# Time mix of a six-stage kernel: blocks taken one at a time, new instruction lists, and the first two blocks' normalisation begun inside the FFN stage ahead

## What was changed

- In the last block of the first FFN stage, the engines now also do the entry of the time mix: VectorE the small vectors, the diagonal matrices and the statistics of blocks 0 and 1, GpSimd their roots, ScalarE the rows of block 0 at unit U-2 and those of block 1 after the block's last step.
- The six splits of weights move to earlier slots.
- `x2` and `z2` are turned into the block's own banks of k and v, no longer into the two "grown" banks, which now serve the grow matmuls alone; the output is turned into the third grown bank.
- Inside the time mix, blocks enter one by one, and all lists stand in a new order. Some steps are cut in two (taking in y and z, the shifted rows for k and r, the factors and the Tanh threshold), and the small GpSimd chains have one or two steps fewer.

```diff
-    SPLIT_SLOTS = {(2, 6): 0, (2, 7): 1, (3, 5): 2, (3, 6): 3, (3, 7): 4, (3, 8): 5}
+    SPLIT_SLOTS = {(2, 5): 0, (2, 6): 1, (2, 7): 2, (3, 0): 3, (3, 3): 4, (3, 5): 5}
...
+                    if entry and (n, p) == (BLOCKS - 1, U - 2):
+                        next_tokens(0)
                 take_out(n)
+
+            def next_tokens(m):
+                act.wait_ge(c["r_rs"].sem, c["r_rs"].at(m + 1))
+                apply_norms(nc, x, entry, m).then_inc(c["r_tok"].sem, 1)
...
+            if entry:
+                next_tokens(1)
...
+            def next_stage(p):
...
+                if p == 1:
+                    prepare_vectors(nc, dve, c, entry["vec"])
+                if p == 2:
+                    prepare_mixing(nc, dve, c, entry["vec"], consts, entry, entry["weights"])
+                if p in (3, 4):
+                    m = p - 3
+                    take_stats(nc, x, entry, m).then_inc(c["r_st"].sem, 1)
+                    dve.wait_ge(c["r_st"].sem, c["r_st"].at(m + 1))
+                    take_moments(nc, entry, m).then_inc(c["r_mom"].sem, 1)
...
+                    if entry and n == BLOCKS - 1 and p in (U - 4, U - 3):
+                        scale_norms(nc, pool, c, consts, entry, p - (U - 4))
...
+def apply_norms(nc, x, entry, m):
+    for dst, scale, bias in (("ytok", 2, 5), ("ztok", 3, 6)):
+        for j in range(BT):
+            r = entry["rs"][:, m]
+            last = nc.scalar.activation(entry[dst][m % 2][:, j], x[:, m * BT + j], ACT.Identity, bias=r[:, bias, j:j + 1],
+                                        scale=r[:, scale, j:j + 1])
+    return last
...
                 if m >= 2:
-                    pe.wait_ge(c["r_g"].sem, c["r_g"].at(m - 1))
-                    pe.wait_ge(c["r_y"].sem, c["r_y"].at(m - 1))
+                    pe.wait_ge(c["r_tok2"].sem, c["r_tok2"].at(m - 1))
+                    pe.wait_ge(c["r_zf2"].sem, c["r_zf2"].at(m - 1))
...
                 pe.wait_ge(c["r_x2"].sem, c["r_x2"].at(m + 1))
-                if m >= 2:
-                    pe.wait_ge(c["r_kx"].sem, c["r_kx"].at(2 * GROWN))
+                pe.wait_ge(c["r_g"].sem, c["r_g"].at(m + 1))
...
-                    last = pe.transpose(grown[h][:, bass.ts(j, P)], x2[h][:, b, 1 + s * P:1 + (s + 1) * P], ident[:])
+                    last = pe.transpose(key_bank(m)[:, bass.ts(j, P)], x2[h][:, b, 1 + s * P:1 + (s + 1) * P], ident[:])
...
-                    last = pe.transpose(grown[2 - 2 * h][:, bass.ts(j, P)], z2tok[h][:, j], ident[:])
+                    last = pe.transpose(val_bank(m)[:, bass.ts(j, P)], z2tok[h][:, j], ident[:])
...
-                    part = mixed[4][:, bass.ts(j, P)]
+                    part = grown[2][:, bass.ts(j, P)]
```

More of the change, by code:

```diff
@@ L108, in __init__, with ffn_stream @@
         self.units, self.shared = weights.units, weights.shared
-def ffn_stream(nc, tag, counts, spare, sb, ps, x, xt, consts, kinds, gate_dram, norm, loads=(), splits=(), out_dram=None):
+def ffn_stream(nc, tag, counts, spare, sb, ps, x, xt, consts, kinds, gate_dram, norm, loads=(), splits=(), out_dram=None, entry=None):
     splits = split_jobs(splits)
@@ L473, in body @@
                         measure(n + 3)
+                    if entry and n == BLOCKS - 1:
+                        next_stage(p)
+            def next_stage(p):
[8 more added lines that the diff above has]
+                    take_moments(nc, entry, m).then_inc(c["r_mom"].sem, 1)
             measure(0)
@@ L604, in ffn_stream, with take_stats, take_moments, scale_norms @@
     c["raw_lo"].base += len(splits)
-def rwkv_phase(nc, counts, spare, sb, ps, x, xt, consts, w, v):
+def take_stats(nc, x, entry, m):
+    for j in range(m * BT, m * BT + BT):
+        last = nc.vector.bn_stats(entry["stats"][:, j], x[:, j])
+    return last
+def take_moments(nc, entry, m):
+    for j in range(m * BT, m * BT + BT):
+        last = nc.vector.bn_aggr(entry["mom"][:, j], entry["stats"][:, j])
+    return last
+def scale_norms(nc, pool, c, consts, entry, m):
+    G = nc.gpsimd
+    some = slice(BT * m, BT * (m + 1))
+    r, mean, var = entry["rs"][:, m], entry["mom"][:, some, 0], entry["mom"][:, some, 1]
+    pool.wait_ge(c["r_mom"].sem, c["r_mom"].at(m + 1))
+    G.tensor_scalar(r[:, 0], var, LN_EPS, None, ALU.add)
+    G.tensor_scalar(r[:, 1], var, 1.0 + LN_EPS, LN_EPS * LN_EPS, ALU.mult, ALU.add)
+    G.tensor_scalar(r[:, 4], mean, -1.0, None, ALU.mult).then_inc(c["r_c1"].sem, 1)
+    pool.wait_ge(c["r_c1"].sem, c["r_c1"].at(2 * m + 1))
+    G.tensor_tensor(r[:, 2:4].rearrange("p a b -> p (a b)"), r[:, 0:2].rearrange("p a b -> p (a b)"),
+                    consts["minus_half"][:, 0:2 * BT], ALU.pow).then_inc(c["r_c1"].sem, 1)
+    pool.wait_ge(c["r_c1"].sem, c["r_c1"].at(2 * m + 2))
+    G.tensor_tensor(r[:, 5:7], r[:, 2:4], r[:, 4:5].broadcast_to([P, 2, BT]), ALU.mult).then_inc(c["r_rs"].sem, 1)
@@ new lines, in apply_norms, with prepare_vectors @@
+def apply_norms(nc, x, entry, m):
[4 more added lines that the diff above has]
+                                        scale=r[:, scale, j:j + 1])
+    return last
+def prepare_vectors(nc, dve, c, v):
+    V = nc.vector
+    dve.wait_ge(c["rw_raw"].sem, c["rw_raw"].at(v["landed"]))
+    for dst, src in (("omk", "tmk"), ("omv", "tmv"), ("omr", "tmr"), ("omck", "cmk"), ("omcr", "cmr")):
+        last = V.tensor_scalar(v[dst], v[src], -1.0, 1.0, ALU.mult, ALU.add)
+    last.then_inc(c["r_om"].sem, 1)
+    V.tensor_tensor(v["nuwh"], v["u"], v["w"], ALU.add).then_inc(c["r_uw"].sem, 1)
+    dve.wait_ge(c["r_uw"].sem, c["r_uw"].at(1))
+    V.tensor_scalar(v["nuwh"], v["nuwh"], -0.5, None, ALU.mult).then_inc(c["r_vec"].sem, 1)
@@ new lines, in prepare_mixing, with rwkv_phase @@
+def prepare_mixing(nc, dve, c, v, consts, entry, w):
+    V = nc.vector
+    dve.wait_ge(c["r_om"].sem, c["r_om"].at(1))
+    for q, om in enumerate(("omk", "omv", "omr")):
+        V.tensor_scalar(entry["diag"][:, q], consts["ident"][:], v[om], None, ALU.mult)
+    V.tensor_scalar(entry["half_ident"][:], consts["ident"][:], 0.5, None, ALU.mult)
+    V.tensor_tensor(w["tm"][:], w["tm"][:], w["tmrow"][:], ALU.mult).then_inc(c["r_prep"].sem, 1)
+def rwkv_phase(nc, counts, spare, sb, ps, x, xt, consts, w, v, entry):
@@ L625, in tiles @@
             return [one(f"{name}{h}", shape, dt) for h in range(2)]
[L627 to L631, removed]
+        stats1, mom1, rs1, ytok, ztok, diag, half_ident = (entry[n] for n in (
+            "stats", "mom", "rs", "ytok", "ztok", "diag", "half_ident"))
+        stats, mom, rs = tiles("stat2", [P, BT, 6]), tiles("mom2", [P, BT, 2]), tiles("rs2", [P, 4, BT])
         y0, mx, x2 = (tiles(n, [P, NS, T1]) for n in ("y0", "mx", "x2"))
         zf, gam, t1, t2, th, rg = (tiles(n, [P, BLK]) for n in ("zf", "gam", "t1", "t2", "th", "rg"))
-        sums, aa = tiles("sums", [P, 1 + BLK]), tiles("aa", [P, 1 + BLK])
+        sums, aa = (tiles(n, [P, 1 + BLK]) for n in ("sums", "aa"))
         z2tok = tiles("z2tok", [P, BT, P])
@@ L752, in _ @@
             turn_x2(0)
+            turn_z2(0)
             turn_x2(1)
             turn_in(2)
+            grow(0)
+            grow(1)
+            mix_key(2)
+            turn_z2(1)
+            shrink(0)
+            mix_val(2)
             turn_in(3)
-            turn_z2(0)
-            turn_z2(1)
-            mix_key(2)
+            grow(2)
+            shrink(1)
+            grow(3)
+            mix_rec(2)
             mix_key(3)
[L760 to L767, removed]
+            shrink(2)
+            shrink(3)
+            grow(4)
+            grow(5)
+            turn_out(0)
+            grow(6)
             mix_val(3)
-            shrink(0, 2)
-            grow(1, 0)
+            shrink(4)
+            turn_x2(2)
+            grow(7)
+            shrink(5)
             mix_rec(3)
[L772 to L780, removed]
+            shrink(6)
+            shrink(7)
+            turn_z2(2)
             turn_out(1)
-            turn_x2(2)
+            grow(8)
             turn_x2(3)
-            turn_z2(2)
-            turn_z2(3)
[L786 to L797, removed]
-            turn_out(2)
[L799 to L802, removed]
+            grow(9)
+            shrink(8)
+            grow(10)
+            grow(11)
+            shrink(9)
+            shrink(10)
+            turn_z2(3)
+            shrink(11)
+            grow(12)
+            turn_out(2)
+            grow(13)
+            grow(14)
+            shrink(12)
+            grow(15)
+            shrink(13)
+            shrink(14)
+            shrink(15)
             turn_out(3)
@@ L811, in tokens, with take_y @@
                 h = m % 2
-                act.wait_ge(c["r_rs"].sem, c["r_rs"].at(m // 2 + 1))
+                act.wait_ge(c["r_rs"].sem, c["r_rs"].at(m + 1))
                 if m >= 2:
                     act.wait_ge(c["r_tt"].sem, c["r_tt"].at(m - 1))
[L815 to L821, removed]
+                apply_norms(nc, x, entry, m).then_inc(c["r_tok"].sem, 1)
+            def take_y(m):
```

(220 more changed lines are left out.)

117 lines of the change are left out of this document (44 added, 73 removed).

## The computation

```python
x = x + 0.5 * ffn0(ln(x))                      # eight experts, top 2, and a shared part
x = x + rwkv(ln(x))                            # the stage that the change acts on

def rwkv(x):                                   # x (8, 256, 128)
    x_prev = concat(x[:, :1], x[:, :-1])
    k, v, r = split(layernorm(x, g1, b1) @ W_tm, 3)
    k = k * tmk + x_prev * (1 - tmk)
    v = v * tmv + x_prev * (1 - tmv)
    r = sigmoid(r * tmr + x_prev * (1 - tmr))
    x = x + r * wkv(time_decay, time_first, k, v)     # recurrence over the 256 tokens
    xp = concat(x[:, -1:], x[:, :-1])
    xn = layernorm(x, g2, b2)
    kk = (xn @ W_cm) * cmk + xp * (1 - cmk)           # 128 -> 512
    rr = sigmoid(xn * cmr + xp * (1 - cmr))
    return x + rr * (square(relu(kk)) @ W_cp)         # 512 -> 128
```

## Where the time went without the edit

| | |
|---|---|
| median of 3 runs | 847.23 us (842.67 to 850.68) |
| the profiled execution's own time | 846.06 us |
| its span | 844.3 us |
| mean granted TensorE clock | 0.908 |
| busy share of the span: PE, DVE, ACT, POOL | 83%, 67%, 49%, 38% |
| last update of x in the first FFN stage (start) | 129.56 us |
| first transpose of the time mix (start) | 142.68 us |
| last update of x in the time mix (start) | 284.91 us |

### Profiler output for the unedited kernel

The page is one execution under the profiler, slowest core; times in us unless marked ns, Lnnn a source line. Parts: engine busy times, 40 slices in busy tenths (PEclk is TensorE's granted clock), DMA queues, the critical chain, the costliest instruction groups (busy, mean ns, idle before and its releaser), DMA issues. The chain is left out here.

```text
span 844.3 us, 12326 instructions
## 1 busy us (share of the span) xinstructions
PE 699.9 (83%) x3996; PEld 514.5 (61%) x3996; DVE 562.8 (67%) x1283; ACT 409.6 (49%) x747; POOL 317.0 (38%) x398
## 2 busy tenths in 40 slices
PE   0979992626766699999999976699999997699997
PEld 0657762222242367777777856677777775477785
DVE  3668673454475578889887766655565655688785
ACT  2545663554312155555555544655555553355554
POOL 1436786000001156664654553232222210264455
PEclk9989995857787899999999996699999998799999
DMA  5335530000000033232212210000000000032222
GB/s 143 86 110 163 162 100 0 1 0 0 0 2 0 0 101 101 91 90 72 102 51 83 76 43 0 1 1 2 2 0 0 0 0 2 31 115 69 78 88 75
DMA packets 32757, 43.10 MB, mean 51 GB/s; under 512 B 5184, under 2 KB 15424, under 8 KB 32704
## 3 DMA queue, kind: packets, MB, share of 16 engines
q1 hardware_dynamic: 32704, 42.46, 16.4%
HBM read 41.13 MB, written 1.31 MB: 50 GB/s over the span
## 5 line engine op out<-in xcount | busy, mean ns | idle before, releaser
L503 POOL TENSOR_TENSOR p_prod<-p_p,p_gate_row 128x512 f32<-128x512 f32 x128 | 201.0, 1579 | 148.0 <-DVE p_p L389 97.1
L303 ACT ACTIVATE p_sil<-p_ps_a 128x512 f32<-128x512 f32 x176 | 105.2, 598 | 144.8 <-PE p_ps_a L100 141.0
L394 DVE TENSOR_TENSOR p_hlo<-p_prod,p_hhi 128x512 fp32r<-128x512 f32 x176 | 148.1, 843 | 1.7 <-ACT p_hhi L312 1.4
L389 DVE TENSOR_TENSOR p_p<-p_sil,p_ps_b 128x512 f32<-128x512 f32 x128 | 87.4, 683 | 66.7 <-ACT p_sil L303 53.7
L312 ACT CAST p_hhi<-p_prod 128x512 fp32r<-128x512 f32 x176 | 107.9, 613 | 21.7 <-POOL p_prod L503 21.6
L98 PE MATMUL p_ps_acc<-p_hhi,w_downhi 128*128 128x512 f32 x176 | 71.6, 407 | 4.1 <-DVE p_hlo L394 4.0
L98 PE MATMUL p_ps_a<-xt_hi,w_uphi 128*128 128x512 f32 x176 | 75.0, 426 | 0.0
L98 PE MATMUL p_ps_b<-xt_hi,w_uphi 128*128 128x512 f32 x176 | 71.6, 407 | 0.3 <-DVE p_prod L389 0.3
L100 PE MATMUL p_ps_b<-xt_hi,w_uplo 128*128 128x512 f32 x176 | 70.7, 402 | 0.0
L99 PE MATMUL p_ps_b<-xt_lo,w_uphi 128*128 128x512 f32 x176 | 70.6, 401 | 0.0
L99 PE MATMUL p_ps_a<-xt_lo,w_uphi 128*128 128x512 f32 x176 | 70.6, 401 | 0.0
(11 more groups left out here) (277 smaller groups left out, 1445.2 us busy)
## 6 DMA issues: line engine op xcount, KB each, us to landing
p_gate_row<-gate_rows SPq DMA_DIRECT2D x128, 256.0 KB, 3.2
w_rawbuf<-in_L_ffn_fc_w_dram SPq DMA_DIRECT2D x3, 512.0 KB, 6.1
w_rawbuf<-in_L_ffn_w_dram SPq DMA_DIRECT2D x3, 512.0 KB, 5.8
out_dram<-x SPq DMA_DIRECT2D x4, 256.0 KB, 3.7
w_rawbuf<-in_L_ffn_shared_w_dram SPq DMA_DIRECT2D x3, 256.0 KB, 4.8
mb_xraw<-in_L_attn_W_B_dram SPq DMA_DIRECT2D x1, 512.0 KB, 4.9
mb_xraw<-in_L_attn_W_C_dram SPq DMA_DIRECT2D x1, 512.0 KB, 5.0
gate_rows<-p_gates_t SPq DMA_DIRECT2D x16, 16.0 KB, 1.4
```

The costliest lines, as they stand in the source:

```text
L303: nc.scalar.activation(sil[:, u % 2], ps_a[:, u % 2], ACT.Silu).then_inc(c["sil"].sem, 1)
L389: nc.vector.tensor_tensor(dst, sil[:, u % 2], ps_b[:, u % 2], ALU.mult).then_inc(c["p1"].sem, 1)
L394: nc.vector.tensor_tensor(hlo[:, u % R], prod[:, u % R], hhi[:, u % R].bitcast(F32), ALU.subtract).then_inc(c["hlo"].sem, 1)
L503: G.tensor_tensor(prod[:, u % R], p1[:, u % 2], gate_row[:, e % ROWS], ALU.mult).then_inc(c["prod"].sem, 1)
```

## Measured

Run time went down by 5.5%.

The kernel takes 799.3 us (median of 4 runs, 795.21 to 803.27) against 844.95 us (median of 4, 841.87 to 850.68): the ratio is 0.9452 (95% interval 0.9377 to 0.9526), a gain of 45.7 us. The forecast of 818 us had the direction right and was 19 us too slow; the time lies outside its range of 803 to 832 us. The profiled execution of the changed kernel is the slowest of its four, so the table's gain of 42.8 us in the span is a little under that of the medians.

A forecast was written before the change was run, and what follows sets the result against it. The prediction took latency along one pair of blocks, not any engine, to bound the stretch; savings of 6, 6 and 19 us made 31, less 2 for waits at low clock, giving 818 us, 803 to 832 in 8 of 10 cases.

The forecast's parts named there:

- What bounds the stage: FFN's last x update to the time mix's last, 155.35 us: no engine bounds it, latency along one pair of blocks does.
- The entry, 6 us saved: The 12.43 us before the time mix's first transpose: rows come from the FFN's last block, FFN ends about 3 us later.
- The first two blocks, 6 us saved: First pair, 44.93 us: block 0 reaches its second statistics well before block 1, against three or so more table loads.
- From there to the end, 19 us saved: After the first pair, 97.99 us with 52.24 us of DVE work: at about 66% DVE busy it takes 79 us.
- The end of the stage: Time mix's end: block 3's channel mix alone stands behind the recurrence, not that of two blocks, which took 35.19 us.
- 2 us taken off for waits at low clock: Taken off the 31 us sum for waits that lists fixed in order bring at low clock.

## Looking back

### Why the prediction was too small

The main cause of the measured gain, 844.95 to 799.3 us, is the new order of the engines' lists in the time mix. The reading of the traces is that by this order VectorE has a block in another phase to work on while it would wait for TensorE or ScalarE. From the first transpose to the last update of x the stage fell from 142.92 to 98.02 us, and VectorE's idle time in it from 69.06 to 20.01 us, while its busy time rose from 73.86 to 78.01. With the pair order put back and the rest of the change kept (but for the bank of the output, which the pair order needs elsewhere), the kernel took 838.87 us; with the new order and the entry undone it took 799.55 us, on the same chip. The order is worth some 39 of the 46 us, given the new banks; the new order with the old banks was not run. Two parts of the 39 us were measured by themselves: 9 us for block 2's channel mix beside block 3's recurrence, and 9 us for one placement, told below. That the rest also comes of blocks in different phases is argued from the waits and not shown step by step.

- **What bounds the stage: right.** The prediction said that no engine does, but the latency along one pair, whose members do each step together while the next engine waits. The waits of VectorE show it: 24.8 us for k's matmuls, 13.4 for the grow matmuls, 12.2 for the logs, 7.5 for the factors before; 5.3, 2.0, 1.8 and 1.2 us after. (Of the 24.8 us, 4.3 lie ahead of the first transpose.)
- **The entry, 6 us saved: wrong, it saved nothing.** The sum took the 12.43 us between the stages and charged the FFN 3 us for splits that stand ahead of expert products, and the rows of block 1 besides. The gap did fall, to 1.49 us, but x's last update in the FFN came 10.51 us later, so that the first transpose moved from 142.68 to 142.25 us only. What set this is ScalarE's list: the rows of block 0 stood ahead of the copy that ends the FFN, and they waited for GpSimd's roots until 135.17 us, though block 0's statistics were done at 124.81. So the copy came at 138.30 us instead of 128.22. The last down projection ended 6.3 us later too, at 134.48 us, but that did not decide: with the splits in their old slots it ended some 3 us sooner, and the copy came at 138.29 all the same, with a kernel time of 799.35 us against 799.3. With the entry back in the stage the kernel took 799.55 us, and the first transpose came at 139.10 us, 3.6 us sooner than before the change: the entry did get shorter, but not by being begun ahead. The missed step is that the prediction counted block 1's rows, behind ScalarE's last step, and put at nothing those of block 0 ahead of it, with the wait for GpSimd that they carry.
- **The first two blocks, 6 us saved: right in kind, a little small.** From the first transpose to block 1's second statistics it took 36.55 us instead of 45.52, 9.0 us less. The extra table loads, four in the whole time mix (nine against five of 1.28 us), did not eat this up.
- **From there to the end, 19 us saved: the term that failed.** The sum took 52 us of VectorE's work at 66% busy, which gives 79 us. It was 61.47 us with 51.74 us of work, 84% busy, and 36 us were saved, 17 more than forecast. From block 1's second statistics to block 3's `x2` (x with the time mix added) VectorE was busy for 35.58 of 39.48 us. The share of 66% was a guess a little above the 53% of before; nothing in the rows set it. A better bound was at hand: the engine's busy time of 73.9 us for the stage, which then took 98.0, and the question of which waits would remain once another block's steps stood between. The misses partly cancel: the entry gave 6 us less than forecast, and the other two terms gave 3 and 17 us more.
- **The end of the stage: right in kind.** Only block 3's channel mix was to stand behind the recurrence. The stretch from block 3's `x2` to the end fell from 34.65 to 21.99 us; with block 2's channel mix held back until block 3's recurrence was done it was 30.31 us, and the kernel took 808.18 us.
- **2 us taken off for waits at low clock: nothing shows them.** The clock rose, from 0.75 to 0.85 over the time mix, and the matmuls took 75.64 us instead of 87.10. Twenty-two matmuls laid in idle time of the kernel before, which raised the mean to 0.84, gave 842.9 us, a ratio of 0.998 (0.9938 to 1.0022). They took back only 4.2 of those 11.5 us, so that a part for the clock, of some 8 us as an estimate, stays possible. It would come as a result of the order: with block 2 alone held back, the clock of the last stretch was 0.83 instead of 1.00. The granted clock of the kernel before is 0.50, the level of 1.2 GHz, from 170 to 190 us; TensorE did nothing from 163.0 to 184.8 us there. It is 1.00, the level of 2.4 GHz, in the last 22 us of the changed time mix, where TensorE was busy for 19.29 us. The Trainium skill, in "TensorE: Matmul & The Clock Gate", Part 1, describes a clock that is halved when the array has been idle and full when it has been busy; the trace agrees.

```profile
170.00:190.00 20.00, 5.21 (x24) 4.98 (x24) 12.10 (x32) 9.53 (x17) 1.70 (x4) 0.50 0.00 0
184.79 0.47 PE L701 MATMUL rw_g<-ident,rw_x 128*128 128x128 f32 x1 [21.77 <-DVE rw_x L1019]
```

A rival was that one bad placement, not the pairs, cost the time: ScalarE's Tanh of r stood ahead of the logs, and held those of blocks 2 and 3 until 224.25 us. Moving that Tanh of all four blocks behind the logs, and nothing else, gave 833.88 us, a ratio of 0.9888 (0.984 to 0.9936), about a fifth of the gain. Whether more such moves within the pair order would come near the new time was not tried.

### What to carry to other kernels

Where a stage of fixed lists is bound by latency, take its floor from the busiest engine's work in that stage (73.9 us here, in a stage of 142.9 that came down to 98.0), and ask which waits another block in another phase can fill. Here 69 us of VectorE's idle time became 20; with two blocks side by side in the same phase, and all else of the change kept, it was 60. Work begun ahead in an earlier stage is paid for by what stands behind it in the same lists: here 10.9 us of the 12.4 between the stages were taken out, and 10.5 us were put into the stage ahead. Undo each part of a large change by itself before trusting its share: the work begun ahead, the most visible part of this one, was worth nothing that could be measured.

### What the runs showed of the hardware

- An operation of VectorE on one column took 2.05 us while GpSimd made the low half of a weight (a subtraction of 1024 columns); in the kernel before, the same operation took 0.15 us, beside a GpSimd operation of 8 columns. The Trainium skill, in "GPSIMD Engine Reference", section 1, says that GpSimd shares its SBUF interfaces with VectorE, with contention for VectorE's instructions with two SBUF inputs; this one has two, and the trace agrees: the five operations ahead of it, with one such input each, took 0.38 us together beside the same GpSimd instruction.

```profile
115.45 2.93 POOL L554 TENSOR_TENSOR w_uplo<-w_rawbuf,w_uphi 128x1024 fp32r<-128x1024 f32 x1
116.06 0.38 DVE L676 TENSOR_SCALAR rw_vec<-rw_vec 128x1 f32<-128x1 f32 x5
116.36 2.05 DVE L678 TENSOR_TENSOR rw_vec<-rw_vec 128x1 f32<-128x1 f32 x1
```

and in the kernel before:

```profile
134.47 0.25 POOL L1223 TENSOR_SCALAR rw_rs_all<-rw_mom_all 128x8 f32<-128x8 f32 x1 [2.62 <-DVE rw_mom_all L943]
134.58 0.15 DVE L1083 TENSOR_TENSOR rw_vec<-rw_vec 128x1 f32<-128x1 f32 x1
```

- A change of ScalarE's table cost some 1.4 us in these lines: the load takes 1.28 us and follows the Ln at once, and the Exp starts 1.94 us after the Ln did, where the next operation without a load starts 0.53 us after that Exp. The Trainium skill, in "ScalarE: Activation LUTs", "What ACT_TABLE_LOAD costs", has the same 1283 ns for the load, and 1380 ns of draining besides, for 2.66 us in all; no such gap stands in these lines, and the measurement decides here.

```profile
157.18 0.63 ACT L916 ACTIVATE rw_sums<-rw_sums 128x512 f32<-128x512 f32 x1
157.82 1.28 ACT L910 ACT_TABLE_LOAD   x1
159.12 0.63 ACT L910 ACTIVATE rw_t<-rw_t 128x512 f32<-128x512 f32 x1
159.65 0.61 ACT L911 ACTIVATE rw_t<-rw_t 128x512 f32<-128x512 f32 x1
```
